# Making the transposed tiles of a normalised input with transposing DMAs instead of TensorE transposes and ScalarE evictions

## What was changed

`xpose` on TensorE and `evict_xT` on ScalarE are gone, with their semaphores. For each tile, SyncE issues one transposing DMA from `xn` to the same place in `xnT` that the eviction wrote. In SyncE's program it stands behind the load of the tile eight further on; both wait for the same normalised tile, and from the third group on the transpose also waits for the projection that frees its buffer. The last eight transposes follow the last load. `project` waits for the four DMAs of its group.

```diff
         @block.sync
         def _(e):
+            def turn(i):
+                g, r = divmod(i, 4)
+                if g >= 2:
+                    e.wait_ge(t_kq, g - 1)
+                e.dma_start_transpose(out=xnT[g % 2].rearrange("p (c f) -> p c f", f=512)[:, :, 128 * r:128 * r + 128],
+                                      in_=xn[:, 1024 * i:1024 * (i + 1)]).then_inc(d_xT[i % 8], 16)
+
             for i in range(NT):
                 if i >= 8:
                     e.wait_ge(a_xn, i - 7)
                 e.dma_start(out=xs[i % 8], in_=xb[128 * i:128 * (i + 1), :]).then_inc(d_x[i % 8], 16)
+                if i >= 8:
+                    turn(i - 8)
+            for i in range(NT - 8, NT):
+                e.wait_ge(a_xn, i + 1)
+                turn(i)
...
-            def evict_xT(i):
-                g, r = divmod(i, 4)
-                e.wait_ge(t_xT, i + 1)
-                if g >= 2:
-                    e.wait_ge(t_kq, g - 1)
-                e.copy(out=xnT[g % 2].rearrange("p (c f) -> p c f", f=512)[:, :, 128 * r:128 * r + 128],
-                       in_=pbh[4 + i % 2].rearrange("p (c f) -> p c f", f=128)).then_inc(a_xT, 1)
...
                 normalise(i)
-                if i >= 1:
-                    evict_xT(i - 1)
                 if i >= 5 and i % 4 == 1:
                     evict_kq(i // 4 - 1)
-            evict_xT(NT - 1)
             evict_kq(NG - 1)
...
-            def xpose(i):
-                e.wait_ge(a_xn, i + 1)
-                if i >= 2:
-                    e.wait_ge(a_xT, i - 1)
-                for j in range(DC):
-                    last = e.transpose(pbh[4 + i % 2][:, 128 * j:128 * j + 128],
-                                       xn[:, 1024 * i + 128 * j:1024 * i + 128 * j + 128], ident[:])
-                last.then_inc(t_xT, 1)
-
             def project(g):
-                e.wait_ge(a_xT, 4 * g + 4)
+                for r in range(4):
+                    e.wait_ge(d_xT[4 * (g % 2) + r], 16 * (g // 2 + 1))
...
             for i in range(NT):
-                xpose(i)
                 if i >= 4 and i % 4 == 0:
                     project(i // 4 - 1)
```

More of the change, by code:

```diff
@@ L149, in build_nc @@
         d_x = [sem(f"d_x{p}") for p in range(8)]
+        d_xT = [sem(f"d_xT{p}") for p in range(8)]
         d_w = [sem(f"d_w{p}") for p in range(2)]
@@ L155, in build_nc @@
         v_mv, v_nmr, v_s1 = sem("v_mv"), sem("v_nmr"), sem("v_s1")
-        a_ln, a_rstd, a_xn, a_xT, a_kq = sem("a_ln"), sem("a_rstd"), sem("a_xn"), sem("a_xT"), sem("a_kq")
-        t_xT, t_kq, t_s1 = sem("t_xT"), sem("t_kq"), sem("t_s1")
+        a_ln, a_rstd, a_xn, a_kq = sem("a_ln"), sem("a_rstd"), sem("a_xn"), sem("a_kq")
+        t_kq, t_s1 = sem("t_kq"), sem("t_s1")
         v_HL, t_rows, v_rows = sem("v_HL"), sem("t_rows"), sem("v_rows")
```

## What the kernel has to compute

```python
def attn(x, Q, K, VO):                       # x (4, 4096, 1024), Q, K (64, 1024)
    xq = einsum('btd,rd->btr', x, Q)
    xk = einsum('bue,re->bur', x, K)
    scores = einsum('btr,bur->btu', xq, xk) / sqrt(1024)
    return einsum('btu,bue->bte', softmax(scores, axis=2), x @ VO)

def ffn(x, weight):
    w_quant = clip(round(weight / w_scale), -1, 1)
    a_quant = round(clip(x / a_scale * 127, -128, 127))
    return einsum('bsi,oi->bso', a_quant, w_quant) * (w_scale * a_scale / 127)

x = x + attn(layernorm(x), Q, K, VO)
x = x + ffn(layernorm(x), weight)
```

## Baseline

| | before |
|---|---|
| time, median of 3 runs (lowest to highest) | 605.57 us (604.28 to 605.78) |
| the profiled execution's own time | 604.86 us |
| its span on the slowest core (core 6) | 603.3 us |
| spans of all cores | 598.9 to 603.3 us |
| TensorE busy | 488.4 us (81%) |
| VectorE busy | 268.2 us (44%) |
| ScalarE busy | 202.5 us (34%) |
| GpSimd busy | 84.0 us (14%) |
| SyncE's DMA queue | 41.95 MB, 21.1% of 16 engines' span |

### Its profile

One profiled execution on the slowest core, in us unless ns is written; L12 is line 12 of the kernel. 1 busy time (PEld: TensorE's weight loads), 2 busy tenths in 40 slices (PEclk: granted clock), 3 DMA queues, 4 the chain that ended last, 5 costly groups with the idle time before them and its releaser, 6 DMA issues.

```text
span 603.3 us, 7806 instructions; the slowest of 8 cores (598.9 to 603.3 us)
## 1 busy us (share of the span) xinstructions
PE 488.4 (81%) x2418; PEld 223.7 (37%) x2418; DVE 268.2 (44%) x508; ACT 202.5 (34%) x333; POOL 84.0 (14%) x38
## 2 busy tenths in 40 slices
PE   0475677599877778949999999999999999986245
PEld 0233333234322333414444444444444444533112
DVE  3657663357464563124351332532532532537443
ACT  1878887256343223103323322233221011110000
POOL 4000000000004999970000000000000000000000
PEclk9967666679998999987999999999999999987578
DMA  8764664500132112110101101001011011120111
GB/s 215 237 191 143 182 198 83 97 2 1 70 136 74 60 46 70 37 70 2 70 1 71 70 2 70 37 36 70 36 36 71 27 44 70 55 85 2 70 70 70
DMA packets 12742, 44.80 MB, mean 74 GB/s; under 512 B 1312, under 2 KB 1312, under 8 KB 12704
## 3 DMA queue, kind: packets, MB, share of 16 engines
q1 hardware_dynamic: 11520, 41.95, 21.1%
q0 software_dynamic: 1184, 2.36, 2.5%
HBM read 38.27 MB, written 8.39 MB: 77 GB/s over the span
## 4 chain that ended last, share of the span: by engine, by line
PE 64%; POOL 12%; issue 7%; ACT 7%; DVE 5%; DMA 4%; POOLq 0%; SPq 0%; DVEq 0%; ACTq 0%
PE pb L565 31%; PE pb L629 10%; PE pb L608 8%; POOL aq L223 5%; POOL aq L225 5%; PE pb L529 4%; PE pb L557 4%; POOL wq L228 2%; PE pb L538 2%; ACT PT L429 2%; DMA PT<-xb 2%; ACT xn L421 2%; PE pb L520 2%; DVE pmax L261 1%; PE pb L618 1%
## 5 line engine op out<-in xcount | busy, mean ns | idle before, releaser
L565 PE MATMUL pb<-PT,xn 128*128 128x512 bf16 x1024 | 247.6, 384 | 1.7 <-DVE xqT L277 0.9
L565 PEld LDWEIGHTS pb<-PT,xn 128*128 128x128 bf16 x1024 | 100.2, 99 | 121.2 <-issue 14.3
L457 ACT ACTIVATE PT<-pb 128x512 bf16<-128x512 f32 x128 | 74.8, 597 | 184.3 <-PE pb L557 184.3
L261 DVE TENSOR_REDUCE pmax<-pb 128x1 f32<-128x512 f32 x128 | 85.6, 689 | 77.7 <-PE pb L538 76.6
L331 DVE SCALAR_TENSOR_TENSOR hx<-pb,rinv,hx 128x512 f32<-128x512 f32 x32 | 22.5, 746 | 145.0 <-PE pb L608 111.9
L629 PE MATMUL pb<-wq,aqT 128*128 128x512 bf16 x256 | 64.3, 409 | 23.6 <-ACT aqT L483 23.6
L520 PE MATMUL pb<-ident,xn 128*128 128x128 bf16 x256 | 29.0, 283 | 45.8 <-ACT xn L421 45.7
L538 PE MATMUL pb<-xkT,xqT 66*128 66x512 bf16 x128 | 49.0, 410 | 19.2 <-DVE pmax L261 15.4
L608 PE MATMUL pb<-VOc,OT 128*128 128x512 bf16 x256 | 59.3, 386 | 0.0
L557 PE MATMUL pb<-xqT,xkT 66*128 66x512 bf16 x128 | 48.1, 393 | 10.0 <-ACT PT L457 8.9
L464 ACT CAST OT<-pb 128x512 bf16<-128x512 f32 x32 | 18.6, 585 | 91.1 <-PE pb L565 91.0
(11 more groups left out here) (59 smaller groups left out, 246.3 us busy)
## 6 DMA issues: line engine op xcount, KB each, us to landing
PT<-xb SPq DMA_DIRECT2D x32, 512.0 KB, 4.4
hx<-wt SPq DMA_DIRECT2D x16, 512.0 KB, 3.2
hx<-xb SPq DMA_DIRECT2D x16, 512.0 KB, 3.2
y<-hx SPq DMA_DIRECT2D x16, 512.0 KB, 2.6
VOc<-vo POOLq DMA_DIRECT2D x1, 2048.0 KB, 17.7
KQT<-kq POOLq DMA_DIRECT2D x1, 256.0 KB, 9.4
```

The costliest lines, as they stand in the source:

```text
L261: e.reduce_max(out=pmax[:, NG * t + j:NG * t + j + 1], in_=pb[S1_BANK[s]][:], axis=AX).then_inc(v_s1, 1)
L457: e.activation(out=PT[n % 2][:, 512 * kb:512 * kb + 512], in_=pb[2 + kb % 2][:], func=AF.Exp).then_inc(a_exp, 1)
L565: last = e.matmul(pb[c % 2][:], xn[:, 1024 * kb + 128 * c:1024 * kb + 128 * c + 128], PT[n % 2][:, 512 * kb:512 * kb + 512], start=(kb == ...
```

## Measured

New time over old: 1.0445, so slower.

| | before | after |
|---|---|---|
| time, median of the runs (lowest to highest) | 604.92 us (604.03 to 605.78, 4 runs) | 631.32 us (630.45 to 634.14, 4 runs) |
| ratio, 95% interval | | 1.0445 (1.0405 to 1.0484) |
| span of the profiled core | 603.3 us | 632.6 us |
| ScalarE busy | 202.5 us | 173.4 us |
| SyncE's DMA queue | 41.95 MB, 21.1% | 50.34 MB, 28.5% |

The account below looks back on a forecast made before the run. The prediction took the DMA engines to bound the opening stage: 60 us of transposes made 105 us with the loads, against 96, plus about 4 us for the last landing instead of 2; 11 us slower, forecast 618 us, range 586 to 690.

Parts of the forecast that it names:

- 105 us with the loads: Opening stage: DMA work of 32 transposes, 60 us together, plus the loads, taken as the stage's new length.
- the 96 us of before: Opening stage before the change: first normalised tile at 17.8 us to last projection's end at 113.8 us, paced by ScalarE.
- 1.89 us for a load and 1.89 us for a transpose: DMA engines, opening stage: full-rate cost of a 0.524 MB load; a 256 KB transpose estimated at half that rate per byte.
- about 4 us more for the last transpose to land: End of the opening stage: the last transpose's landing, about 4 us, where transpose and eviction took 2.
- 40 us in 75: Opening stage before the change: TensorE's idle time, read as its transposes waiting for ScalarE.
- The work removed: Opening stage: 32 evictions of 0.996 us, 32 us of ScalarE, and TensorE's transposes.
- The best case of the prediction: Opening stage: transposes at loads' rate, 0.94 us each; VectorE paces, about 9.3 us a group; kernel near 588; faster 0.36.
- 22 us less and 2 more for the last landing: Opening stage: 74 us at VectorE's pace, 22 us less at best; last landing about 4 us where 2 before.

## Looking back

### Why the prediction was wrong

The prediction said slower by about 12 us, at 618 us, in a range of 586 to 690; measured were 631.32 us against 604.92, slower by 26.4. The direction held; the size was more than double, and its mechanism was a different one. That 631.32 lies in the range says little, since the range is 104 us wide.

**The main cause.** ScalarE's program evicts the projection of a group after it has normalised only two tiles of the next, and the transposing DMAs put a landing of about 6 us into that loop, where a transpose and an eviction had taken 1.0 us each. A group of four tiles went from 12.0 to 15.3 us. With that eviction moved two tiles later, and nothing else changed, the kernel took 613.09 us: 18.2 of the 26.4 us were this loop. It takes both things, the order and the long landing: with the order left alone and 24 of the 32 loads of the input left out, a transpose landed in 3.3 us instead of 5.7 in the median, and a group took 11.5 us. The second cause is the 4 MB load of the output weight, which starts after 28 tiles and now shares the DMA engines with transposes that the stage's end waits for; one took 18.2 us to land. With that load alone moved behind the stage the kernel took 623.56 us, 7.8 us less. With both edits it took 601.92 us, 0.36% under the kernel before. A smaller piece is the start: the first projection began at 32.37 us instead of 28.75; with those 24 loads left out it began at 26.35.

**The step that failed.** The prediction took the DMA engines as a capacity, full at a share of 1.0, and the stage as the sum of their work: "105 us with the loads", 11 us more than the 96 us of before once the last landing was added. Measured from the first normalised tile at 16.8 us to the last projection's end at 142.7 us it was 126 us, 30 us more. The sum was made of 1.89 us for a load and 1.89 us for a transpose. The size of a transpose was near: the queue's packets rose from 21.1% of 603.3 us to 28.5% of 632.6 us, 53 us for 32, or 1.66 us each. What was wrong is that their sum sets the pace. The kernel before, with the same 32 transposes added to unused memory, took 604.52 us, ratio 1.0004, while the share read up to 1.16. So engine work is no floor under this stage. What the loads and transposes do to each other is lengthen the landings, and that costs only where somebody waits for one.

**The term that was missing.** The landing was counted once, as "about 4 us more for the last transpose to land". It was paid in every round of the loop. Reading ScalarE's program order would have shown it: normalise, normalise, evict the last projection, with two tiles of the next group still behind it. At 12.0 us a group, exchanging the last tile's 2 us for a landing of 6 adds about 4 us a round, close to the 3.3 measured over the first five rounds; this is an estimate, which leaves out ScalarE's saved evictions and SyncE's 2.6 us of issuing. The idle time of TensorE that the prediction named, 40 us in 75, misled too: 19.2 us of it is the wait before the first tile, counted from the start of the kernel.

**The load at the end of the stage.** It didn't appear in the prediction at all. In the trace of the kernel before it starts at 97.0 us, behind the last of the input's loads, and no engine waits for a DMA from then until the stage ends. With the 32 unread transposes added to the kernel before, one of them took 17.8 us to land beside that load, and the time stayed the same. The change made the stage's end wait for DMAs, and 7.8 us appeared.

**What held.** The work removed was real: ScalarE's busy time fell by 29.1 us. The best case of the prediction was VectorE's pace and a kernel near 588 us; its own terms, 22 us less and 2 more for the last landing, give 586. Once both waits and 24 of the 32 loads were gone, 587.64 us was measured. That the numbers meet is partly luck: the prediction's case kept all loads, and a group took 10.1 us where it had 9.3. With all loads and both edits 601.92 us is left, so the loads on the shared queue take 14.3 us of that gain, 6.4 of them before the first projection. Whether through the engines or through SyncE's time to issue them stays open.

### What to carry to other kernels

When a step is moved from engines to a DMA, look first at which in-order program waits for its result before it can feed the next round: the landing time is then paid each round, however idle the DMA engines are, and an eviction a few instructions later can give it back. Then list the large transfers that used to overlap freely and now run beside a DMA that somebody waits for. A DMA share near 1.0 is no proof of a limit; adding traffic that nobody reads, to the kernel before, tests that directly.

### What the runs showed of the hardware

- A transposing DMA of 256 KB in bf16 landed 3.0 us after issue at the least, 3.3 us in the median with only the first eight tiles loaded, 5.7 us beside the loads, and 18.2 us at the longest beside the 4 MB load (19.3 us with only eight tiles loaded).
- It held SyncE's queue for at least 1.22 us, against 0.33 us for a 512 KB load in the kernel before, and for 13.0 us once beside the 4 MB load.
- It moved its data in small packets: the queue's packets rose from 11,520 to 45,312 for 8.39 MB more, 1,056 a transpose of 248 bytes on average.
- The mean DMA share of a window of 15 us went up to 1.16 at 284 GB/s with loads and transposes mixed in the kernel before with 32 added transposes, and to 1.12 at 295 GB/s and 1.17 at 269 GB/s in the kernel with both edits; loads alone read 189 GB/s at 0.68 and 235 GB/s at 0.77. The Trainium skill ("DMA: Bandwidth & Descriptors", Latency and other measured facts) gives 261 GB/s for one transposing kernel. No run here had transposes alone at their limit, so it is neither borne out nor contradicted.
- The clock granted to TensorE made no difference to the projections. The kernel before was granted 1.00 up to 30 us and 0.61 to 0.73 from there to 105 us. The kernel after, with the transposes gone from TensorE, was granted 1.00 (2.4 GHz) up to 45 us, 0.81 in the next 15 us, 0.50 (1.2 GHz) from 60 to 75 us and 0.61 from there to 120 us. The projection that began at 63.35 us, at 0.50, took 3.57 us in the trace, as did the one at 56.17 us in the kernel with both edits, at 1.00. The projections' matmuls took 606 ns in the mean before and 616 ns after, 0.6 us over 64 of them.
